# Mixture-of-experts feed-forward: all experts for all tokens, or each token only to its two experts

### What does this kernel compute?

```python
x = x + xattn(layernorm(x), ctx, mask, Wq, bq, Wkv, bkv, Wo, bo)   # 16 heads, 64 keys
x = x + ffn(layernorm(x), Wg, bg, W1, b1, W2, b2)

def ffn(x, Wg, bg, W1, b1, W2, b2):
    gate_probs = softmax(x @ Wg + bg)
    _, top_idx = top_k(gate_probs, 2)
    expert_mask = one_hot(top_idx, 8).sum(-2)
    selected = gate_probs * expert_mask
    selected = selected / (selected.sum(-1, keepdims=True) + 1e-08)
    h = gelu(einsum('bsf,efh->bseh', x, W1) + b1)
    expert_out = einsum('bseh,ehf->bsef', h, W2) + b2
    return einsum('bsef,bse->bsf', expert_out, selected)
```

### What was edited?

The feed-forward works on rows sorted by expert. Each token's normalised row is held twice in `x2n`, with its number behind it. The rank of a row within its expert is made by matmuls with a triangular matrix (`ranks`) and turned into a row number of the scratch tensor `x_slots` (`places`), which was filled with blank rows; 16 indirect DMAs of 128 rows each scatter the rows (`send`). 15 blocks of 256 rows are read back: block n < 8 is the first of expert n, the other 7 are found from the counts (`table`), and their weights, high and low parts, are copied within SBUF (`dynamic_weights`, 1 MB each). A block is 2 units: each `up` 6 and each `down` 6 matmuls of 256 columns. Its output is turned, scattered by row number to `y_slots`, and at the end both results of each token are read back, weighted and added. The split of all weights into high and low parts moves ahead of the blocks, to ScalarE, GpSimd and VectorE.

```diff
+    TOP = 2
+    BS = 2 * P
+    CAP = T * P
+    ROW = P + 4
+    NB = (TOP * T * P + E * (BS - 1)) // BS
+    DYN = NB - E
+    PARTS = CAP // BS
+    ENT = E * PARTS
...
         @block.sync
...
+            sp.wait_ge(blank_ready, 2)
+            sp.dma_start(x_slots.rearrange("(p n s) c -> p n (s c)", p=P, s=2),
+                         blank[:].rearrange("p s c -> p (s c)").unsqueeze(1).to_broadcast([P, (ENT + 1) * BS // (2 * P), 2 * ROW])).then_inc(blanked, 16)
+            sp.wait_ge(sent, 16 * TOP * T)
+            for e in range(E):
+                sp.dma_start(x_in[:, e, :, :], slots_n[e * PARTS]).then_inc(ld_slots[e], 16)
+            sp.wait_ge(table_ready, 2)
+            for i in range(DYN):
+                entry = sp.value_load(entry_i[0:1, i:i + 1], min_val=0, max_val=ENT - 1)
+                sp.dma_start(x_in[:, E + i, :, :], slots_n[1:ENT + 1][bass.ds(entry, 1)].rearrange("a p s c -> (a p) s c")).then_inc(ld_slots[E + i], 16)
+            for r in range(4):
+                sp.wait_ge(y_sent[r], 32 * len(range(r, NB, 4)))
+            sp.dma_start(y_first, y_slots[0:T * P].rearrange("(t p) d -> p t d", p=P)).then_inc(ld_first, 16)
+            sp.dma_start(y_second[:], y_slots[T * P:2 * T * P].rearrange("(t p) d -> p t d", p=P)).then_inc(ld_second, 16)
...
         @block.gpsimd
...
+            def send(b):
+                pool.wait_ge(placed, b + 1)
+                pool.wait_ge(x2n_twice, b + 1)
+                for t in range(TB * b, TB * (b + 1)):
+                    for k in range(TOP):
+                        pool.indirect_dma_start(x_slots[0:ENT * BS], bass.IndirectOffsetOnAxis(ap=place[:, t, k:k + 1], axis=0),
+                                                x2n[:, t, k, :], None).then_inc(sent, 16)
+            weight_lo(0)
+            second_rstd(0)
+            weight_lo(1)
+            second_rstd(1)
+            weight_lo(2)
+            pool.wait_ge(ids_ready, 1)
+            pool.wait_ge(blanked, 16)
+            send(0)
+            second_rstd(2)
+            send(1)
+            second_rstd(3)
+            send(2)
+            send(3)
+            def dynamic_weights(i):
+                if i >= 4:
+                    pool.wait_ge(down_done, 2 * (E + i - 4) + 2)
+                expert = pool.value_load(expert_i[0:1, i:i + 1], min_val=0, max_val=E - 1)
+                pool.dma_start(w_of(E + i, slice(0, 2)).unsqueeze(1), w_hl[:, bass.ds(expert, 1), :, :]).then_inc(ld_dyn[i], 16)
...
+            for n in range(NB):
+                pool.wait_ge(y_copied, n + 1)
+                for s in range(2):
+                    pool.indirect_dma_start(y_slots[:], bass.IndirectOffsetOnAxis(ap=x_in[:, n, s, P:P + 1].bitcast(U32), axis=0),
+                                            y_rows[:, n % 4, s, :], None, bounds_check=TOP * T * P - 1, oob_is_err=False).then_inc(y_sent[n % 4], 16)
+                if n >= E and n + 4 - E < DYN:
+                    dynamic_weights(n + 4 - E)
...
         @block.scalar
...
                 sums_of(b)
+                if b < B - 1:
+                    weight_hi(2 * b)
+                    weight_hi(2 * b + 1)
...
-                act.activation(bank[jj % RING][:], bank[jj % RING][:], ACT.Gelu_apprx_tanh,
-                               bias=bias_cols[:, col:col + 1]).then_inc(gelu_done, 1)
+                for k in range(2):
+                    cols = slice(k * BS, (k + 1) * BS)
+                    act.activation(bank[j % RING][:, cols], bank[j % RING][:, cols], ACT.Gelu_apprx_tanh,
+                                   bias=b1_of(n, c0 + k)).then_inc(gelu_done, 1)
...
         @block.vector
...
+            for n in range(3):
+                split_x(n)
+            for n in range(NB):
+                hid_low(2 * n)
+                if n >= 1:
+                    bias_y(n - 1)
+                if n + 3 < NB:
+                    split_x(n + 3)
+                hid_low(2 * n + 1)
+                if n >= 1:
+                    copy_y(n - 1)
+            bias_y(NB - 1)
+            copy_y(NB - 1)
+            dve.wait_ge(ld_first, 16)
+            for t in range(T):
+                dve.scalar_tensor_tensor(out=x1[:, t, :], in0=y_first[:, t, :], scalar=share[:, t, 0:1], in1=x1[:, t, :],
+                                         op0=ALU.mult, op1=ALU.add).then_inc(out_step, 1)
+            dve.wait_ge(ld_second, 16)
+            for t in range(T):
+                dve.wait_ge(out_step, t + 1)
+                dve.scalar_tensor_tensor(out=y_out[:, t, :], in0=y_second[:, t, :], scalar=share[:, t, 1:2], in1=x1[:, t, :],
+                                         op0=ALU.mult, op1=ALU.add).then_inc(out_ready, 1)
...
         @block.tensor
...
+            ranks(1)
+            turn_x2(B - 2)
+            gates(B - 2)
+            project(B - 1)
+            ranks(2)
+            turn_x2(B - 1)
+            gates(B - 1)
+            ranks(3)
+            table()
...
+            def up(j):
+                n, c0 = j // 2, 2 * (j % 2)
+                if c0 == 0:
+                    pe.wait_ge(xlo_ready, n + 1)
+                    pe.wait_ge(*((wlo_ready[n], 1) if n < E else (ld_dyn[n - E], 16)))
+                if j >= RING:
+                    pe.wait_ge(lo_ready, j - RING + 1)
+                for k in range(2):
+                    w = slice((c0 + k) * P, (c0 + k + 1) * P)
+                    for m, (a, x) in enumerate(((0, xT_hi), (0, xT_lo), (1, xT_hi))):
+                        ins = pe.matmul(bank[j % RING][:, k * BS:(k + 1) * BS], w_of(n, a)[:, w], x[:, n % 4, :],
+                                        start=(m == 0), stop=(m == 2))
+                ins.then_inc(up_done, 1)
...
+            for n in range(3):
+                turn_slots(n)
+            for j in range(RING):
+                up(j)
+            for n in range(NB):
+                for j in (2 * n, 2 * n + 1):
+                    down(j)
+                    if j % 2 == 0:
+                        if n >= 1:
+                            turn_y(n - 1)
+                        if n + 3 < NB:
+                            turn_slots(n + 3)
+                    if j + RING < UNITS:
+                        up(j + RING)
+            turn_y(NB - 1)
```

More of the change, by code:

```diff
@@ L104, in build, with over_v @@
         k_blk = sb("k_blk", [P, G, B, GH, SK], F32R)
+        v_at = (nc.sbuf_base + 31) // 32 * 32
         v_blk = sb("v_blk", [P, B, PR * VS])
+        def over_v(name, shape, dt, at):
+            return nc.alloc_sbuf_tensor_at(name, shape, dt, offset=v_at + at)
+        xT_hi = over_v("xT_hi", [P, 4, BS], F32R, 0)
+        xT_lo = over_v("xT_lo", [P, 4, BS], F32R, 4096)
+        y_sb = over_v("y_sb", [P, 2, BS], F32, 8192)
+        y_rows = over_v("y_rows", [P, 4, 2, D], F32, 10240)
+        y_second = over_v("y_second", [P, T, D], F32, 14336)
         stats = sb("stats", [P, T, 6])
@@ new lines, in build @@
+        chosen = sb("chosen", [P, T, TOP, E])
+        both = sb("both", [P, T, E])
+        before = sb("before", [P, T + 1, E])
+        place_of = sb("place_of", [P, T, TOP, E])
+        place = sb("place", [P, T, TOP], U32)
+        gate = sb("gate", [P, T, 2, E])
+        gsum = sb("gsum", [P, T])
+        norm = sb("norm", [P, T])
+        share = sb("share", [P, T, TOP])
+        earlier = sb("earlier", [P, P])
+        ones = sb("ones", [P, P])
+        consts_i = sb("consts_i", [P, 1 + DYN + E], I32)
@@ new lines, in build @@
+        consts = sb("consts", [P, 1 + DYN + E])
+        counts = sb("counts", [P, ENT])
+        filled = sb("filled", [ENT, 1])
+        passed = sb("passed", [ENT, DYN])
+        entry_i = sb("entry_i", [P, DYN], I32)
+        expert_i = sb("expert_i", [P, DYN], I32)
+        own_expert = sb("own_expert", [P, DYN, E])
+        bias_part = sb("bias_part", [P, DYN, HC, E])
+        bias_dyn = sb("bias_dyn", [P, DYN, HC + 1])
+        blank = sb("blank", [P, 2, ROW])
+        x_slots = nc.dram_tensor("x_slots", [(ENT + 1) * BS, ROW], F32)
@@ L191, in build @@
         var2, rstd2_ready, x2n_ready = sem("var2"), sem("rstd2_ready"), sem("x2n_ready")
[L192 to L198, removed]
+        x2T_done, x2T_ready, x2n_twice = (sem(n) for n in ("x2T_done", "x2T_ready", "x2n_twice"))
@@ L199, in build @@
+        bias_dyn_ready = sem("bias_dyn_ready")
+        whi_ready = [sem(f"whi_ready{e}") for e in range(E)]
+        wlo_ready = [sem(f"wlo_ready{e}") for e in range(E)]
+        ld_dyn = [sem(f"ld_dyn{i}") for i in range(DYN)]
+        ld_slots = [sem(f"ld_slots{n}") for n in range(NB)]
+        slotsT_done, xhi_ready, xlo_ready = sem("slotsT_done"), sem("xhi_ready"), sem("xlo_ready")
         up_done, gelu_done = sem("up_done"), sem("gelu_done")
         hid_split, lo_ready, down_done = (sem(n) for n in ("hid_split", "lo_ready", "down_done"))
-        sel_stored = sem("sel_stored")
@@ L236, in x2_bank @@
         def x2_bank(b):
-            return 6 if b < BH else 7
+            return (6, 6, 0, 1)[b]
         K_ORDER = (2, 3, 0, 1)
@@ L252, in after @@
```

(141 more changed lines are left out.)

353 lines of the change are left out of this document (118 added, 235 removed).

### What did one profiled run look like?

How to read it: one execution, slowest core, us unless ns; L and a number is a source line. 1 busy time by engine, 2 the same in 40 slices (tenths; PEclk the granted TensorE clock), 3 DMA queues, 4 the chain that set the end, 5 groups by cost and what they waited for, 6 DMA issues and landing times.

```text
span 171.3 us, 2057 instructions
## 1 busy us (share of the span) xinstructions
PE 148.4 (87%) x649; PEld 110.7 (65%) x649; DVE 115.6 (67%) x259; ACT 113.3 (66%) x210; POOL 69.6 (41%) x82
## 2 busy tenths in 40 slices
PE   4978529999798866996999899999999998999981
PEld 3634328677686734863777677766777776787671
DVE  4699986469797796817665775567566667646661
ACT  3179036685746259798587788878788876888800
POOL 7589896000463312100315750354553058423330
PEclk9999656999999999997899999999999999999999
DMA  4405899300000000047249100000000000000004
GB/s 137 115 0 92 221 323 334 107 0 0 2 0 0 2 4 0 0 149 254 92 146 299 52 0 0 0 0 0 4 2 0 0 0 0 0 4 0 0 0 122
DMA packets 11332, 10.55 MB, mean 62 GB/s; under 512 B 1058, under 2 KB 8138, under 8 KB 11322
## 3 DMA queue, kind: packets, MB, share of 16 engines
q1 hardware_dynamic: 10834, 9.87, 18.6%
q0 software_dynamic: 112, 0.39, 1.3%
q10 hardware_dynamic: 376, 0.16, 0.4%
HBM read 9.47 MB, written 0.56 MB: 59 GB/s over the span
## 4 chain that ended last, share of the span: by engine, by line
PE 63%; DVE 21%; issue 5%; ACT 4%; DMA 2%; POOL 2%; POOLq 1%; DVEq 0%
PE bank L1047 24%; PE bank L1031 23%; PE bank L930 5%; DVE xn L604 4%; DVE nmax L662 3%; DMA x_sb<-in_x 2%; PE bank L879 2%; PE bank L890 2%; DVE sumT L678 2%; DVE stats L596 2%; PE bank L942 2%; DVE q_st L652 2%; PE bank L1072 1%; PE bank L915 1%; ACT bank L552 1%
## 5 line engine op out<-in xcount | busy, mean ns | idle before, releaser
L807 DVE TENSOR_TENSOR k_blk<-bank,k_blk 128x512 fp32r<-128x512 f32 x64 | 43.9, 688 | 34.6 <-ACT k_blk L557 34.2
L552 ACT ACTIVATE bank<-bank,bias_cols 128x512 f32<-128x512 f32 x64 | 42.4, 664 | 18.9 <-PE bank L1031 18.8
L1047 PE MATMUL bank<-k_blk,w_hi 128*128 128x512 f32 x128 | 42.4, 412 | 5.8 <-DVE k_blk L807 3.5
L557 ACT CAST k_blk<-bank 128x512 fp32r<-128x512 f32 x64 | 37.9, 594 | 0.0
L1047 PEld LDWEIGHTS bank<-k_blk,w_hi 128*128 128x128 f32 x128 | 22.7, 191 | 16.5 <-issue 8.3
L435 POOL TENSOR_TENSOR acc<-acc,probs_mem 128x512 f32<-128x512 f32 x15 | 19.5, 1300 | 33.9 <-DVE probs_mem L800 33.9
L382 POOL TENSOR_TENSOR w_lo<-w_sb,w_hi 128x512 fp32r<-128x512 f32 x16 | 20.9, 1305 | 26.9 <-DVE w_hi L815 26.5
L1031 PE MATMUL bank<-x2T_hi,w_hi 128*128 128x512 f32 x64 | 26.1, 408 | 0.0
L1031 PE MATMUL bank<-x2T_lo,w_hi 128*128 128x512 f32 x64 | 25.8, 403 | 0.0
L1031 PE MATMUL bank<-x2T_hi,w_lo 128*128 128x512 f32 x64 | 25.6, 400 | 0.0
L1047 PE MATMUL bank<-k_blk,w_lo 128*128 128x512 f32 x64 | 25.6, 400 | 0.0
(11 more groups left out here) (113 smaller groups left out, 186.9 us busy)
## 6 DMA issues: line engine op xcount, KB each, us to landing
w_sb<-in_L_ffn_W SPq DMA_DIRECT2D x16, 256.0 KB, 5.7
sel_b<-sel_all SPq DMA_DIRECT2D x16, 256.0 KB, 4.9
x_sb<-in_x SPq DMA_DIRECT2D x2, 256.0 KB, 4.1
out_y<-x_sb SPq DMA_DIRECT2D x2, 256.0 KB, 2.3
k_blk<-k_blk POOLq DMA_DIRECT2D x1, 384.0 KB, 4.1
ctx_sb<-in_ctx ACTq DMA_DIRECT2D x1, 128.0 KB, 3.7
wkv_sb<-in_L_xattn_Wkv SPq DMA_DIRECT2D x1, 128.0 KB, 3.6
wq_sb<-in_L_xattn_Wq SPq DMA_DIRECT2D x1, 64.0 KB, 3.3
```

The source lines that it names most:

```text
L552: act.activation(bank[jj % RING][:], bank[jj % RING][:], ACT.Gelu_apprx_tanh, bias=bias_cols[:, col:col + 1]).then_inc(gelu_done, 1)
L557: act.copy(hid_hi[:, j % RING, :], bank[j % RING][:]).then_inc(hid_split, 1)
L807: dve.tensor_tensor(hid_lo[:, jj % RING, :], bank[jj % RING][:], hid_hi[:, jj % RING, :].bitcast(F32), ALU.subtract).then_inc(lo_ready, 1)
L1047: ins = pe.matmul(bank[4 + jj // HC % 2][:], a[:, slot, 1, w], m[:, jj % RING, :], start=(hc == 0 and n == 0), stop=(hc == HC - 1 and n == 2))
```

### How long did it take before?

| what | value |
| --- | --- |
| time, median of 3 | 173.5 us |
| the profiled execution's own time | 173.13 us |
| its span in the profile | 171.3 us |
| PE (matmul) busy | 148.4 us, 87% |
| PEld (weight load) busy | 110.7 us, 65% |
| DVE (VectorE) busy | 115.6 us, 67% |
| ACT (ScalarE) busy | 113.3 us, 66% |
| POOL (GpSimd) busy | 69.6 us, 41% |
| mean granted TensorE clock, share of full | 0.96 |
| the chain that ended last: PE, DVE | 63%, 21% |
| moved by DMA | 10.55 MB |

### Did it help?

Change in run time: +17.2%.

The change made the kernel slower: 203.4 us (median of four runs, 202.4 to 205.1) against 174.0 us for the kernel before, run beside it; the ratio is 1.172, 95% interval 1.162 to 1.182. The prediction was 157 us, 146 to 169. Executions of one kernel differ by up to 3.5%; ratios with an interval are those of the faster executions of each kernel, and where none is given the medians are compared.

The account below looks back on a forecast made before the run. Matmuls bound the old feed-forward; changed blocks were put at three engines near 3 us plus waits. Block 0 at 86.5, 57 us for 15 blocks, 12 for the end, 2 more as time: 157 us, 8 in 10 between 146 and 169.

Parts of the forecast that it names:

- the 62.3 us of the prediction: Kernel before the change: the feed-forward fills the kernel from the first `up` at 62.3 us nearly to the span's end.
- Three of 512 columns take 0.70 us, and a block's 24 matmuls of 256 take 2.8: TensorE in the blocks: three 512-column matmuls take 0.70 us; at 256 columns a pair takes 0.23, a block's 24 take 2.8.
- The prices of ScalarE and VectorE, by halved widths: ScalarE and VectorE in a block: 3.0 us each, by halved widths; a short Gelu 0.45 us by estimate.
- Block 0 starts at about 86.5: Path into the first block: residual at 65.2 us, rank by about 72, then scatters, landing, reading back, turning and splitting.
- 3.8 us a block, 57 us for 15: The 15 blocks: three engines near 3 us with waits between them, put at 3.8 us a block, 57 in all.
- The end adds 12 us: After the blocks end at 143.5: last scatter, its landing, reading back, adds and store add 12 us, a span of 155.5.
- The strongest way to slower: transfers of 3 us each pace the blocks, 205 us: GpSimd rival: 3 us indirect transfers end sends near 95 us and pace blocks; near 205 us; slower by over 1%: 0.09.
- The chance of 9% for slower: Whole kernel: chance 0.09 that the change is slower by over 1%, against 0.88 for faster by over 1%.

### Why was the prediction wrong?

**The main cause of the slowdown: the routing is a chain that nothing overlaps.** The kernel before has its first feed-forward matmul at 59.2 us (the 62.3 us of the prediction is a later one's), beside the end of attention; the changed one at 104.7. The blocks save 26.4 us, the late start costs 45.5 and the end 12.5, which is the whole difference of 31.6 between the two profiled executions. Of the late start 9.5 us are a longer attention and 36 the routing behind it. From the end of attention to the first block TensorE works 12 of 35.6 us, at a granted clock of 0.55. Runs took pieces out of start and blocks. Replacing the sixteen indirect scatters by plain transfers that wait for no rank gave 193.8 us and cut the 36 us of routing to 29; leaving out the 1 MB copies of weights gave 188.7 us, by the blocks alone; both gave 181.5. With the block's waits mended too it took 170.1 us, and with five low parts of weights not computed ahead of the first block 162.4, the routing then at 24 (and attention in the profiled execution 4.3 us shorter by itself). So the smaller arithmetic pays, once the path into it is shortened: 4% and 7% below the kernel before, though these kernels leave out part of the routing or of the numbers. A kernel that keeps all of it and is faster was not made.

**"Three of 512 columns take 0.70 us, and a block's 24 matmuls of 256 take 2.8": right.** Six take 0.72 us at full clock, 24 make 2.87. The prices of ScalarE and VectorE, by halved widths, held too (a short Gelu 0.444 us for an estimate of 0.45).

**"Block 0 starts at about 86.5": 104.7, 18 us off, the largest error.** The sum took the start of the last batch's residual from the trace of before, 65.2 us, and let it stand. It starts at 79.9, and that is 14.7 of the 18. About 5 us of it are one step, and runs show it: the small norm of batch 2 was put behind four scatters on GpSimd, VectorE waits 5.2 us for it, and the last batch stands behind that in its own list. In the kernels without that order the residual starts 6.2 us after attention's last value matmul, in the change 11.2. The other 9.5 us are attention, whose last value matmul moved from 59.2 to 68.7, and no run parts them. What the trace shows on its chain: the rounding of weights in ScalarE's list in front of the next exponentials, 2 us for each of three batches; a VectorE norm that took 2.61 us for 0.60 beside GpSimd's making of low parts; and half clock, a granted clock of 0.79 for 1.00 from 36 to 60 us. Another 2.1 us were there before the first rounding (ScalarE's copy of `sumT` at 38.26, before at 36.16), and executions of the changed kernels differ by 4.3 us in the end of attention alone. The rest of the path came near in sum, 24.7 us for 21.3: norm, gate and rank 10.3 us for 6.8 (TensorE at half clock), scatters and landing 8.3 for 9, the reading back 2.3 for 4, turning and splitting of three blocks, at half clock, 3.8 for 1.5. Scatters were sized well: one every 1.27 us for 1.5.

**"3.8 us a block, 57 us for 15": 80 us.** Two separate errors. The steady block took 4.43 us, because VectorE's split of later rows stands ahead of the difference that TensorE waits for; with only that order changed a block took 3.38 us, all of it TensorE, and the kernel 192.6. And weight copies were taken as hidden. The copy for block 12 may start only when block 8 is done and stands behind block 8's scatters in GpSimd's list, while TensorE asks for it two blocks ahead of use: two waits of 5.2 us, each followed by matmuls at half clock. Without the copies the blocks take 65.3 instead of 79.8 us.

**"The end adds 12 us": 18.4.** The term was too small as a whole. From the start of the last `down` (184.5) its rows are ready after 1.8 us, wait 1.8 for their scatters (1 us of it behind the block before), two scatters take 2.3 and the last lands 1.1 later; then come the reading back of 4.3, sixteen small additions of 4.3 in all, and the store. No run here shortened it: it is 18.2 to 18.5 in every one.

**"The strongest way to slower: transfers of 3 us each pace the blocks, 205 us": the time was right by luck.** The sends did end near 95 us, as that rival had it, but because the last residual came 14.7 us late: a scatter took 0.98 us. Two of them took 2.6 in a block of 4.43, and they paced nothing in the middle. What it had right is that weight copies in the same queue are felt, in two waits of 5.2 us. The chance of 9% for slower was too small for a sum whose path into the first block began at a time taken over unchanged from the kernel before and went through transfers for which it had no row.

**A repair that did not work.** Moving the norms ahead of the scatters on GpSimd was to give 4 to 5 us and cost 5 (208.5 us). The last batch was freed by those 5 us, but the sends ended no earlier, the copies of 1 MB went out ahead of the block loads, and the first load of 132 KB took 11.76 us instead of 2.27.

### What carries over to other kernels?

Before counting what a sparse form saves, write down when its first useful matmul can start and what can run beside the routing: here 26 us saved in the blocks met 45 us of late start and 12 of a longer end. Every operation that a change puts into an in-order list (a cast ahead of the next exponentials, a norm behind scatters, a split ahead of a difference) is priced where it stands, by who waits behind it, and not by its own duration. When weights are fetched into a ring of buffers, count from the moment a buffer is free and its transfer asked for to the moment the engine first wants it: here TensorE, two blocks ahead of use, wanted the weights of two blocks 0.5 and 0.7 us before their copies were asked for, since the copies stood behind scatters, and a copy took 5.5 and 4.4 us to land. And before a profile of one edit is compared with that of another, align the two at a point that neither edit touches: here attention alone moved by up to 4.3 us.

### What did the runs show of the hardware that was not expected?

- Large copies issued from GpSimd slow small loads issued from the sync queue. Loads of 132 KB landed in 2.1 to 2.8 us with no copies, in 2.3 to 11.6 beside four copies of 1 MB, and the first of them in 11.76 where two copies had been asked for before it. The Trainium skill, "DMA: Bandwidth & Descriptors", section "Issuing engines are not separate DMA queues", says that transfers of all issuing engines run on the same 16 DMA engines and interleave; the traces agree, with these numbers.
- A short VectorE operation can wait out a whole GpSimd operation: four of 0.2 to 0.3 us took 2.3 each beside GpSimd operations of 2.31, and in the changed kernel itself one of 0.34 took 2.39 beside one of 2.36. It goes the other way as well: scatters of 0.96 us took 1.7 to 2.6 while VectorE split weights.
- An indirect scatter of 128 rows (528 bytes each) holds GpSimd for 0.96 to 0.98 us and one can follow another after 1.27 us. The data of most lands 2.1 to 2.3 us after issue, of a few up to 3.5.
- TensorE's granted clock stood at 0.50 from 80 to 110 us of the changed kernel: 25 us of scattered small matmuls and then the first 24 block matmuls, which took 0.21 us each, later ones 0.12. Each later wait of 5.2 us was followed by six matmuls in 1.62 us instead of 0.72.
